# Spreading the maximum products of the last cross attention over each step, and another form of its negation

## The chip, the cores and the metric

The program runs on one core of one Trainium2 chip. The metric is the device time of one execution in microseconds (us). A core has the engines TensorE (PE, with PEld for its weight loads), VectorE (DVE), ScalarE (ACT), GpSimd (POOL) and SyncE (SP, which issues DMAs here). Each runs its own list of instructions in order and waits for the others on semaphores.

## The reference, cut to what matters

The model is a decoder of two layers, each with self attention, cross attention and a feed-forward part. The change touches one stage: the second attention (`a2`) of the second layer's cross block, with 16 heads of 32 channels, 4 batches of 256 queries and a context of 1601 rows.

```python
xn = _ln(x, lnx_g, lnx_b)
yn = _ln(y, lny_g, lny_b)                       # y: the context, (4, 1601, 64)
q = jnp.einsum('bsc,hcd->bhsd', xn, wq)
k = jnp.einsum('btc,hcd->bhtd', yn, wk)
v = jnp.einsum('btc,hcd->bhtd', yn, wv)
a = jax.nn.softmax(jnp.einsum('bhsd,bhtd->bhst', q, k) * D ** (-0.5), axis=-1)
o = jnp.einsum('bhst,bhtd->bhsd', a, v)
```

A softmax needs, for every query and head, the maximum of 1601 scores before the exponentials can be taken.

## The kernel before, in words

The stage is `stage_cross` (tiles named `ta_...` in the trace). It works on 16 groups `s`; a group is one batch and 4 heads. A group is worked in 7 steps `p` (`STEPS`), each of two context tiles of 128 rows; the last step has one tile of 65 rows. The PE computes the scores of a group twice:

- **Maximum products** (`ring`, kind `max`, L1776): 32 bf16 products per group, queries on the partitions, 401 context columns each, into one PSUM bank. The DVE reduces each over its columns (L1861, tile `ta_mxp`). They are made one group ahead: group `s + 1`'s maxima are made beside the work of group `s`. `MAX_AT` gives 6, 6, 5, 5, 5, 5, 0 of them to the steps 0 to 6.
- **Transposed scores** (`transposed_scores`, L1812 and L1816): context on the partitions, four heads side by side in row strips of 32, in fp32; a second small product adds minus the maximum (`ta_shiftT`). The ACT takes the exponential of the whole step in one instruction (`exponent`, L1884, tile `ta_prob`).
- **Value products** (`weigh`, L1832): four heads side by side in column strips of 32; each tile's four products are eight records in the trace. The sums of the probabilities are made by a product with ones: in the steps of `ADDED` (0, 1, 2, 4, 5) the POOL first adds the two tiles (`add`, L1948, outputs `z` and `yT` in the trace) and one set of four products (L1838) follows a step later; in steps 3 and 6 each tile has its own four products with ones.
- **Key and value projections** (`ring`, kinds `key` L1781 and `value` L1789): in steps 0 to 3 an even group projects keys, an odd group values, for two later groups at once. The ACT copies them out (`take`).

Three PSUM banks (0, 1 and 7) form a ring for the maximum products, the projections and the shift. The class `Turns` lists the slots of the ring in the order in which the PE fills them; a slot can be filled once the slot three places before it has been read (`free`). The two banks of a projection follow the step's maximum products in that list, so the second one waits for the reduction of the step's last maximum product but one.

The PE's order in a step before the change is written out in its loop: transposed scores of step `p`; the step's first three maximum products (slot list 0); all value products of the step before; the other maximum products and the projections (slot list 1). So the value products that stand in step `p` are those of step `p - 1`, in step 0 those of the group before's step 6.

At the end of a group's maxima the DVE takes the maximum over the chunks (L1864, tile `ta_mx`), writes its negation in bf16 (L1869, the `high` part of `ta_negm`) and the rest of the negation (L1871, the `low` part). The PE turns both round (L1797, kind `shift`, in step 6), the ACT copies them to `ta_shiftT` (L1902), and the transposed scores of the next group's step 0 wait for that copy.

The program printed here shows the functions that the change touches.

Of the kernel before, what the change touches and what calls it, by code (L numbers as in the profile page):

```python
# [1519 lines left out]
class Turns:  # L1520


    def __init__(self, groups, tiles):
        self.slots = {}
        self.max_at, self.made_at = {}, {}
        self.reads = []
        self.groups = groups
        for s in range(-2, groups):
            for p in range(STEPS):
                late = []  # L1530
                if s % 2 == 0 and s + 2 < groups and p < 4:
                    late += [("key", s + 2, p), ("key", s + 3, p)]
                if s % 2 == 1 and s + 1 < groups and p < 4:
                    late += [("value", s + 1, p), ("value", s + 2, p)]
                if 0 <= s + 1 < groups and p == STEPS - 1:
                    late.append(("shift", s + 1, 0))
                m = [("max", s + 1, n) for n in range(*MAX_AT[p])] if 0 <= s + 1 < groups else []
                early, m = m[0:3], m[3:]
                for when, some in ((0, early), (1, m + late)):
                    self.slots[s, p, when] = some  # L1540
                    for slot in some:
                        self.reads.append(slot)
                        table = self.max_at if slot[0] == "max" else self.made_at
                        table[slot] = len(table)
        self.index = {slot: n for n, slot in enumerate(self.reads)}
# [10 lines left out]
STEPS = 7  # L1556
# [127 lines left out]
def stage_cross(nc, k, name, scale, cT, wk, wv, q, qh, ql, both, out):  # L1684
# [35 lines left out]
    with ExitStack() as ctx:  # L1720
# [28 lines left out]
        with nc.Block() as block:  # L1749
            @block.tensor  # L1750
            def _(pe):
# [65 lines left out]
                                            onesb[r, 0:rows], shiftT[r, s % 2, :], start=False, stop=True)  # L1817
                    ins.then_inc(st_ready.s, 1)

                def weigh(s, p):  # L1820
                    n = s * STEPS + p
                    pe.wait_ge(exp_done.s, exp_done.at(n + 1))
                    if p == 0:
                        pe.wait_ge(taken.s, taken.at(turns.made_at["value", s, 3] + 1))
                        pe.wait_ge(out_read.s, out_read.at(s))
                    for t in tiles_of(p):
                        rows = tile_rows(t)
                        for ones in (False,) if p in ADDED else (False, True):
                            for g in range(G):
                                w = k.ones[0:rows, 0:32] if ones else vs[0:rows, s % 3, t, 32 * g:32 * g + 32]  # L1830
                                o = k.ps[32 * g:32 * g + 32, 6, N * ones:N * ones + N]
                                ins = pe.matmul(o, w, prob[0:rows, n % 3, g, (t % 2) * N:(t % 2 + 1) * N],  # L1832
                                                start=(t == 0 and not ones), stop=(t == KT_CTX - 1), skip_group_check=True)
                    if p - 1 in ADDED:
                        m = sums_made(s, p - 1)
                        pe.wait_ge(added.s, added.at(m))
                        for g in range(G):
                            ins = pe.matmul(k.ps[32 * g:32 * g + 32, 6, N:2 * N], k.ones[:, 0:32], both[m % 2][:, g * N:(g + 1) * N],  # L1838
                                            start=False, stop=False, skip_group_check=True)
                    ins.then_inc(probs_used.s, 1)  # L1840

                for s in range(-2, NS):
                    for p in range(STEPS):
                        if s >= 0:
                            transposed_scores(s, p)
                        for slot in turns.slots[s, p, 0]:
                            ring(slot)
                        if s * STEPS + p > 0:
                            weigh(*divmod(s * STEPS + p - 1, STEPS))
                        for slot in turns.slots[s, p, 1]:  # L1850
                            ring(slot)
                weigh(NS - 1, STEPS - 1)

            @block.vector
            def _(v):
                for s in range(NS):
                    for n in range(32):
                        slot = ("max", s, n)
                        qt, g, c = n // 16, n // 4 % 4, n % 4
                        v.wait_ge(scores.s, scores.at(32 * s + n + 1))  # L1860
                        v.tensor_reduce(mxp[:, qt * G + g, c:c + 1], k.ps[:, turns.bank(slot), 0:401], AX.X,  # L1861
                                        ALU.max).then_inc(scores_read.s, 1)
                    v.wait_ge(scores_read.s, scores_read.at(32 * (s + 1)))
                    v.tensor_reduce(mx[:, :], mxp[:, :, :], AX.X, ALU.max).then_inc(vec.s, 1)  # L1864
                    v.wait_ge(vec.s, vec.at(2 * s + 1))
                    if s > 1:
                        v.wait_ge(made.s, made.at(turns.made_at["shift", s - 2, 0] + 1))
                    high, low = negm[:, s % 2, :, 0], negm[:, s % 2, :, 1]
                    v.tensor_scalar(high, mx[:, :], -1.0, None, ALU.mult).then_inc(vec.s, 1)  # L1869
                    v.wait_ge(vec.s, vec.at(2 * s + 2))  # L1870
                    v.scalar_tensor_tensor(out=low, in0=mx[:, :], scalar=-1.0, in1=high,  # L1871
                                           op0=ALU.mult, op1=ALU.subtract).then_inc(negmax.s, 1)

            @block.scalar
            def _(a):
                def exponent(s, p):
                    n = s * STEPS + p
                    a.wait_ge(st_ready.s, st_ready.at(n + 1))
                    if n > 2:
                        a.wait_ge(probs_used.s, probs_used.at(n - 2))  # L1880
                        a.wait_ge(added.s, added.at(sums_made(*divmod(n - 3, STEPS))))
                    ts = tiles_of(p)
                    rows, w = tile_rows(ts[-1]), len(ts) * N
                    a.activation(prob[0:rows, n % 3, :, 0:w], k.ps[0:rows, 2:6, 0:w], ACT.Exp,  # L1884
                                 scale=scale).then_inc(exp_done.s, 1)

                def take(slot):
                    kind, s, n = slot
                    a.wait_ge(made.s, made.at(turns.made_at[slot] + 1))
                    bank = k.ps[:, turns.bank(slot), :]  # L1890
                    if kind == "key":
                        if n == 0 and s > 3:
                            a.wait_ge(split.s, split.at(2 * (s - 3)))
                        t0, w = CHUNKS[n]
                        ins = a.activation(k32[:, s % 4, t0:t0 + w], bank[:, 0:w], ACT.Copy)
                    elif kind == "value":
                        t0, t1 = 4 * n, min(4 * n + 4, KT_CTX)
                        rows = tile_rows(t1 - 1)
                        ins = a.activation(vs[0:rows, s % 3, t0:t1, :], bank[0:rows, 0:(t1 - t0) * P].rearrange(
                            "p (t c) -> p t c", c=P), ACT.Copy)  # L1900
                    else:
                        ins = a.activation(shiftT[:, s % 2, :], bank[:, 0:N], ACT.Copy)  # L1902
                    ins.then_inc(taken.s, 1)

                def results(s):
                    a.wait_ge(probs_used.s, probs_used.at((s + 1) * STEPS))
                    if s > 1:
                        a.wait_ge(divided.s, divided.at(s - 1))
                    a.activation(sums[:, s % 2, N:2 * N], k.ps[:, 6, N:2 * N], ACT.Ln).then_inc(logged.s, 1)
                    a.activation(sums[:, s % 2, 0:N], k.ps[:, 6, 0:N], ACT.Copy).then_inc(out_read.s, 1)  # L1910
                    a.wait_ge(logged.s, logged.at(s + 1))
                    a.activation(inv[:, s % 2, :], sums[:, s % 2, N:2 * N], ACT.Exp, scale=-1.0).then_inc(inverted.s, 1)

                for s in range(-2, NS):
                    for p in range(STEPS):
                        if s >= 0:
                            exponent(s, p)
                        if s > 0 and p == 0:
                            results(s - 1)
                        for slot in turns.slots[s, p, 1]:  # L1920
                            if slot[0] != "max":
                                take(slot)
                results(NS - 1)
# [1088 lines left out]
```

## Time and profile before

| what | value |
|---|---|
| median of 3 runs | 2300.92 us (2299.53 to 2311.4) |
| profiled execution | 2307.22 us, span 2305.4 us |
| mean granted TensorE clock over the span | 0.865 |
| PE / PEld / DVE / ACT / POOL busy | 1750.2 / 993.8 / 1174.0 / 935.6 / 509.7 us |
| `stage_cross`, maximum products and DVE's reductions | 512 and 512 |

The span is the time from the first to the last instruction of the profiled execution; the rest of its time lies around the program. Busy time of the PE counts records that overlap one another (matmuls are pipelined and their ends are modelled), so distances between starts say more than busy times. A step of the stage runs from the first L1812 record of one step to that of the next.

### The profile page before, as it was taken

The page shows a single profiled execution, that of the slowest core. Times are in us where ns is not written, and L with a number is a line of the kernel's source. Part 1 is how long each engine was busy: PE and PEld are TensorE (multiplying, and loading weights), DVE is VectorE, ACT ScalarE, POOL GpSimd, SP SyncE. Part 2 cuts the span into 40 slices and gives each one's busy share as a digit, 9 for nine tenths or more (in the row PEclk, how much of TensorE's full clock was granted, in tenths as well). Part 3 has the DMA queues.
Part 4 walks back from the last instruction along what each step waited for, and adds up shares of the span by engine and source line. Part 5 has one row for each costly group of instructions (what it writes and reads, how often), then busy time and mean ns, then how long its engine had stood idle before and what let it go on. Part 6 is the DMA issues. An engine that isn't in the chain of part 4 may idle for free. (4 is left out here: it accounts for less than half of the span.)

```text
span 2305.4 us, 42707 instructions
## 1 busy us (share of the span) xinstructions
PE 1750.2 (76%) x16463; PEld 993.8 (43%) x16463; DVE 1174.0 (51%) x2350; ACT 935.6 (41%) x1531; POOL 509.7 (22%) x358
## 2 busy tenths in 40 slices
PE   2772763899997269989995897158888888897498
PEld 1551542333434236643554465124444444444365
DVE  2673673888881333359443483635555554551322
ACT  1441442577773222211453253124555554553133
POOL 2112122000000000027442000013554554442000
PEclk8795885799998579989998798558999998999699
DMA  8414214222200211000000000131211221200010
GB/s 226 116 55 118 61 34 118 41 39 39 39 14 1 97 41 41 27 0 0 1 1 1 1 2 15 33 86 29 51 39 39 51 51 27 52 23 1 19 36 27
DMA packets 110672, 97.72 MB, mean 42 GB/s; under 512 B 20992, under 2 KB 94888, under 8 KB 109992
## 3 DMA queue, kind: packets, MB, share of 16 engines
q1 hardware_dynamic: 110504, 95.40, 16.1%
q8 instruction: 115, 1.88, 0.3%
q14 instruction: 53, 0.43, 0.1%
HBM read 52.87 MB, written 22.74 MB: 33 GB/s over the span
## 5 line engine op out<-in xcount | busy, mean ns | idle before, releaser
L1861 DVE TENSOR_REDUCE ta_mxp<-ps 128x1 f32<-128x401 f32 x512 | 264.4, 569 | 267.1 <-PE ps L1776 264.3
L2280 DVE TENSOR_REDUCE ac_mxp<-ps 128x2 f32<-128x802 f32 x256 | 239.7, 986 | 60.4 <-PE ps L2203 58.6
L2306 ACT ACTIVATE cT<-ps 128x512 f32<-128x512 f32 (+1 forms) x416 | 215.1, 604 | 90.3 <-PE ps L2219 77.4
L1884 ACT ACTIVATE ta_prob<-ps 128x2048 f32<-128x2048 f32 (+1 forms) x112 | 196.5, 1755 | 122.6 <-PE ps L1816 122.6
L2203 PE MATMUL ps<-kflat,ac_qb 48*128 48x401 bf16 x512 | 111.8, 360 | 52.7 <-DMA kflat<-kd 27.8
L1812 PE MATMUL ps<-qxf,ta_k 32*128 32x256 f32 (+1 forms) x1664 | 135.7, 410 | 11.4 <-ACT ta_shiftT L1902 9.2
L1776 PE MATMUL ps<-ta_kb,ta_qb 96*128 96x401 bf16 x512 | 131.1, 356 | 13.0 <-DMA ta_kb<-ta_kh 12.3
L2219 PE MATMUL ps<-ac_qb,kflat 50*128 50x256 bf16 x768 | 124.0, 281 | 12.2 <-ACT cT L2306 4.9
L2552 PE MATMUL ps<-xT,e_wi 128*128 128x512 f32 x256 | 116.2, 609 | 14.8 <-DMA e_wd<-in_e_down 10.3
L1948 POOL TENSOR_TENSOR yT<-ta_prob 128x1024 f32<-128x1024 f32 x40 | 94.1, 2352 | 141.7 <-ACT ta_prob L1884 122.1
L2562 PEld LDWEIGHTS ps<-e_wd,e_hid 128*128 128x128 f32 x1024 | 116.9, 192 | 7.7 <-issue 7.7
L2239 PE MATMUL ps<-cT,vflat 128*32 128x256 f32 (+1 forms) x1664 | 119.3, 403 | 0.5 <-ACT cT L2306 0.5
L1948 POOL TENSOR_TENSOR z<-ta_prob 128x1024 f32<-128x1024 f32 x40 | 94.1, 2353 | 108.5 <-ACT ta_prob L1884 87.3
L1832 PE MATMUL ps<-ta_prob,ta_vs 128*32 128x256 f32 (+1 forms) x1664 | 118.1, 391 | 0.0
L2562 PE MATMUL ps<-e_wd,e_hid 128*128 128x128 f32 x1024 | 116.9, 275 | 0.0
L2609 DVE SCALAR_TENSOR_TENSOR x<-ps,weight,x 128x128 f32<-128x128 f32 x128 | 36.1, 344 | 134.7 <-PE ps L2562 134.7
L1812 PEld LDWEIGHTS ps<-qxf,ta_k 32*128 32x128 f32 (+1 forms) x1664 | 66.8, 186 | 59.1 <-issue 36.9
L675 PE MATMUL ps<-a_kb,a_qb 96*128 96x128 bf16 (+1 forms) x256 | 48.7, 266 | 52.6 <-DMA a_kb<-k 51.6
L1086 POOL TENSOR_TENSOR turned<-turned,fenc 128x512 f32<-128x512 f32 x32 | 40.1, 1264 | 216.9 <-DVE turned L1073 216.8
L2219 PEld LDWEIGHTS ps<-ac_qb,kflat 50*128 50x128 bf16 x768 | 46.7, 96 | 95.3 <-ACT cT L2306 71.5
L2601 DVE TENSOR_TENSOR e_hid<-e_gate,ps 128x512 f32<-128x512 f32 x64 | 43.6, 687 | 83.5 <-ACT e_gate L2578 83.5
L2336 POOL TENSOR_TENSOR oc<-ac_sums,ac_inv 128x512 f32<-128x512 f32 x8 | 10.3, 1292 | 324.0 <-ACT ac_inv L2320 324.0
(325 smaller groups left out, 3401.9 us busy)
## 6 DMA issues: line engine op xcount, KB each, us to landing
ta_kb<-ta_kh SPq DMA_DIRECT2D x128, 100.1 KB
ta_kb<-ta_kl SPq DMA_DIRECT2D x64, 100.1 KB
kflat<-kd SPq DMA_DIRECT2D x32, 150.1 KB
v<-p_vt SPq DMA_DIRECT2D x16, 256.0 KB, 3.2
a_vs<-v SPq DMA_DIRECT2D x32, 128.0 KB, 2.6
e_wi<-in_e_in SPq DMA_DIRECT2D x8, 512.0 KB, 3.5
e_wd<-in_e_down SPq DMA_DIRECT2D x16, 256.0 KB, 3.6
kd<-c_part SPq DMA_DIRECT2D x36, 100.0 KB, 2.3
```

The costliest lines, as they stand in the source:

```text
L1776: pe.matmul(bank[:, 0:401], qb[:, s % 2, g, qt * P:(qt + 1) * P], kb[:, s % 2, g, c * 400:c * 400 + 401], start=True, stop=True).then_inc( ...
L1812: pe.matmul(k.ps[0:rows, 2 + g, (t % 2) * N:(t % 2 + 1) * N], k32[r, s % 4, t * P:t * P + rows], q[r, part(s), cols], start=True, stop=False)
L1832: ins = pe.matmul(o, w, prob[0:rows, n % 3, g, (t % 2) * N:(t % 2 + 1) * N], start=(t == 0 and not ones), stop=(t == KT_CTX - 1), skip_gro ...
L1861: v.tensor_reduce(mxp[:, qt * G + g, c:c + 1], k.ps[:, turns.bank(slot), 0:401], AX.X, ALU.max).then_inc(scores_read.s, 1)
L1884: a.activation(prob[0:rows, n % 3, :, 0:w], k.ps[0:rows, 2:6, 0:w], ACT.Exp, scale=scale).then_inc(exp_done.s, 1)
L1948: g_.tensor_tensor(both[m % 2].rearrange("p (g n) -> p g n", g=G), prob[:, n % 3, :, 0:N], prob[:, n % 3, :, N:2 * N], ALU.add).then_inc(a ...
L2219: ins = pe.matmul(bank[:, t * N:(t + 1) * N], kb[r, s % NB, g // 2, t0:t0 + P], qb[r, s % NB, g // 2, :], start=True, stop=True)
L2239: ins = pe.matmul(k.ps[32 * g:32 * g + 32, 7, c0:c0 + N], vflat[0:rows, a0:a0 + 32], prob[0:rows, slot(s, u), cols:cols + N], start=(t == ...
L2280: v.tensor_reduce(mxp[:, :, j // 4, j % 4], k.ps[:, 2 * (m % 2):2 * (m % 2) + 2, 0:401], AX.X, ALU.max).then_inc(scores_read.s, 1)
L2306: a.activation(prob[0:rows, slot(s, u), :], k.ps[0:rows, 4 + n % 3, :], ACT.Exp, scale=scale).then_inc(exp_done.s, 1)
L2552: ins = pe.matmul(k.ps[:, 2 * n + u % 2, :], wi[:, par, n * F + f * P:n * F + (f + 1) * P], rhs, start=True, stop=True)
L2562: ins = pe.matmul(k.ps[:, 4 + c, t * P:(t + 1) * P], hid[:, f, (c * 4 + t) * P:(c * 4 + t + 1) * P], wd[:, par, f * C:(f + 1) * C], start= ...
```

## The change: slots in five lists, value products in three pieces, a negation with two inputs

The slot lists of a step become five. With 5 maximum products in a step the lists hold 1, 1, 1, 1, 1 of them, with 6 they hold 2, 1, 1, 1, 1; the projections stay behind the last one. The value products of a step are issued in pieces: tile 0, tile 1, and the POOL's added sums. The PE's order in a step becomes: transposed scores, list 0, piece 0, list 1, piece 1, list 2, piece 2, list 3, list 4. A piece that has nothing to do (the second tile of step 6; the sums behind steps 0 and 4) issues nothing. The order of the slots in the ring is the same as before, and so are all semaphore counts. The negation `-1 * mx` becomes `-2 * mx + mx`, by an instruction that reads `mx` twice.

```diff
-                early, m = m[0:3], m[3:]
-                for when, some in ((0, early), (1, m + late)):
+                first = len(m) - 4
+                for when, some in ((0, m[0:first]), (1, m[first:first + 1]), (2, m[first + 1:first + 2]),
+                                   (3, m[first + 2:first + 3]), (4, m[first + 3:] + late)):
...
-                def weigh(s, p):
+                def weigh(s, p, piece):
                     n = s * STEPS + p
-                    pe.wait_ge(exp_done.s, exp_done.at(n + 1))
-                    if p == 0:
-                        pe.wait_ge(taken.s, taken.at(turns.made_at["value", s, 3] + 1))
-                        pe.wait_ge(out_read.s, out_read.at(s))
-                    for t in tiles_of(p):
+                    if piece == 0:
+                        pe.wait_ge(exp_done.s, exp_done.at(n + 1))
+                        if p == 0:
+                            pe.wait_ge(taken.s, taken.at(turns.made_at["value", s, 3] + 1))
+                            pe.wait_ge(out_read.s, out_read.at(s))
+                    for t in tiles_of(p)[piece:piece + 1]:
...
+                        if t == tiles_of(p)[-1] and p - 1 not in ADDED:
+                            ins.then_inc(probs_used.s, 1)
-                    if p - 1 in ADDED:
+                    if piece == 2 and p - 1 in ADDED:
...
-                    ins.then_inc(probs_used.s, 1)
+                        ins.then_inc(probs_used.s, 1)
...
-                        for slot in turns.slots[s, p, 0]:
-                            ring(slot)
-                        if s * STEPS + p > 0:
-                            weigh(*divmod(s * STEPS + p - 1, STEPS))
-                        for slot in turns.slots[s, p, 1]:
-                            ring(slot)
-                weigh(NS - 1, STEPS - 1)
+                        for when in range(5):
+                            for slot in turns.slots[s, p, when]:
+                                ring(slot)
+                            if s * STEPS + p > 0 and when < 3:
+                                weigh(*divmod(s * STEPS + p - 1, STEPS), when)
+                for piece in range(3):
+                    weigh(NS - 1, STEPS - 1, piece)
...
-                    v.tensor_scalar(high, mx[:, :], -1.0, None, ALU.mult).then_inc(vec.s, 1)
+                    v.scalar_tensor_tensor(out=high, in0=mx[:, :], scalar=-2.0, in1=mx[:, :],
+                                           op0=ALU.mult, op1=ALU.add).then_inc(vec.s, 1)
...
-                        for slot in turns.slots[s, p, 1]:
+                        for slot in turns.slots[s, p, 4]:
                             if slot[0] != "max":
                                 take(slot)
```

## Rows read from the trace of the kernel before

**Rows 1.** Busy time by stretch: window, PE, PEld, DVE, ACT, POOL busy, granted clock, DMA.
```profile
1700.00:1800.00 100.00, 87.68 (x1167) 43.17 (x1164) 54.26 (x105) 51.76 (x57) 51.02 (x24) 1.00 0.19 43
1900.00:2000.00 100.00, 88.81 (x1094) 43.23 (x1095) 49.41 (x96) 48.87 (x55) 46.26 (x22) 0.93 0.14 33
```

**Rows 2.** Timeline of PE, steps 0 to 2 of an even group: start, length, line, count.
```profile
1700.71 0.64 PE L1832 MATMUL ps<-ta_prob,ta_vs 65*32 65x256 f32 x8
1702.14 0.69 PE L1776 MATMUL ps<-ta_kb,ta_qb 96*128 96x401 bf16 x3
1703.73 0.94 PE L1781 MATMUL ps<-cT,wc 64*128 64x401 f32 x4 [0.90 <-DVE ta_mxp L1861]
1704.60 0.71 PE L1812 MATMUL ps<-qxf,ta_k 32*128 32x256 f32 x8
...
1706.53 1.07 PE L1832 MATMUL ps<-ta_prob,ta_vs 128*32 128x256 f32 x16
1707.53 0.70 PE L1776 MATMUL ps<-ta_kb,ta_qb 96*128 96x401 bf16 x3
1709.12 0.94 PE L1781 MATMUL ps<-cT,wc 64*128 64x400 f32 x4 [0.89 <-DVE ta_mxp L1861]
1709.99 0.71 PE L1812 MATMUL ps<-qxf,ta_k 32*128 32x256 f32 x8
...
1711.29 0.69 PE L1776 MATMUL ps<-ta_kb,ta_qb 96*128 96x401 bf16 x3
1711.91 1.07 PE L1832 MATMUL ps<-ta_prob,ta_vs 128*32 128x256 f32 x16
1712.80 0.61 PE L1838 MATMUL ps<-yT,ones 128*32 128x256 f32 x8
1713.35 0.52 PE L1776 MATMUL ps<-ta_kb,ta_qb 96*128 96x401 bf16 x2
1714.45 0.94 PE L1781 MATMUL ps<-cT,wc 64*128 64x400 f32 x4 [0.59 <-DVE ta_mxp L1861]
```

**Rows 3.** Timeline of DVE beside them, its reductions of the maximum products.
```profile
1702.53 1.54 DVE L1861 TENSOR_REDUCE ta_mxp<-ps 128x1 f32<-128x401 f32 x3 [0.52 <-PE ps L1776]
1706.29 3.16 DVE L1861 TENSOR_REDUCE ta_mxp<-ps 128x1 f32<-128x401 f32 x6 [2.23 <-PE ps L1776]
1713.73 1.06 DVE L1861 TENSOR_REDUCE ta_mxp<-ps 128x1 f32<-128x401 f32 x2 [0.51 <-PE ps L1776]
```

**Rows 4.** Timeline of all engines, end of that group: steps 5 and 6.
```profile
1726.73 1.88 ACT L1884 ACTIVATE ta_prob<-ps 128x2048 f32<-128x2048 f32 x1 [2.79 <-PE ps L1816]
...
1728.24 0.52 PE L1776 MATMUL ps<-ta_kb,ta_qb 96*128 96x401 bf16 x2
1728.69 2.37 POOL L1948 TENSOR_TENSOR yT<-ta_prob 128x1024 f32<-128x1024 f32 x1 [0.45 <-ACT ta_prob L1884]
1728.69 0.66 PE L1812 MATMUL ps<-qxf,ta_k 32*65 32x256 f32 x8
...
1729.94 1.16 DVE L1869 TENSOR_SCALAR ta_negm<-ta_mx 128x8 bf16<-128x8 f32 x1
1730.28 0.61 PE L1838 MATMUL ps<-z,ones 128*32 128x256 f32 x8
1731.13 0.19 DVE L1871 SCALAR_TENSOR_TENSOR ta_negm<-ta_mx,ta_negm 128x8 bf16<-128x8 f32 x1
1731.47 0.30 PE L1797 MATMUL ps<-identb,ta_negm 128*32 128x128 bf16 x8 [0.57 <-DVE ta_negm L1871]
```

**Rows 5.** Instructions by tile, the negation here and in another stage: ns min/median/max.
```profile
L1450 DVE TENSOR_SCALAR ta_negm<-ta_mx x16: 184/186/186, 1304.5 to 1389.9; 128x8 bf16<-128x8 f32 x16
...
L1869 DVE TENSOR_SCALAR ta_negm<-ta_mx x16: 185/1156/1157, 1560.2 to 2064.9; 128x8 bf16<-128x8 f32 x16
```

**Rows 6.** A DVE sum of two SBUF inputs in another stage: one line's durations.
```profile
L1064 DVE TENSOR_TENSOR k<-turned x11: 679/1375/1744, 1059.0 to 1091.0; 128x512 f32<-128x512 f32 x11
```

**Rows 7.** Timeline of that stage, POOL and DVE.
```profile
1022.74 1.27 POOL L1086 TENSOR_TENSOR turned<-turned,fenc 128x512 f32<-128x512 f32 x1 [1.56 <-DVE turned L1073]
1023.17 1.38 DVE L1064 TENSOR_TENSOR q<-turned 128x512 f32<-128x512 f32 x1
```

## The prediction

> **What bounds the kernel now.** I read the page first: 40 slices show where the PE is nearly full, and the stage with the `ta_` tiles is one such stretch. The chain of waits that ended last covers only the end of the kernel, so the stage has to be read by itself. The busy times by stretch [rows 1] say that PE is 88 of 100 us busy there at a granted clock of 1.00 (the 2.4 GHz level), DVE 54, ACT 52, POOL 51: whoever lengthens PE's own list pays, unless PE waits at that place anyway. The timelines [rows 2 to 4] then show the steps, and the reader is to see two kinds of hole. First, PE loses about 0.1 us at each change between kinds of product. Second, it waits for DVE at two places: before the projections of steps 0 to 3, and before the turning of the negated maximum at the end of a group.
>
> **The price of a change of kind.** Three maximum products take 0.62 us from their first start to the next value product (1711.29 to 1711.91), two take 0.45 up to the next transposed score (1728.24 to 1728.69) [rows 2, 4]: 0.17 per product, and 0.45 - 2 x 0.17 = 0.11 us over for the change. Two tiles of value products take 0.89 (1711.91 to 1712.80), so 0.445 for a set of four; the set of sums takes 0.55 up to the next maximum product [rows 2], 0.105 over. It isn't a wait for a semaphore: each maximum product carries its own wait for its bank, and inside a run of them no gap stands. So each extra place where value products are cut open by a maximum product costs 0.11 + 0.105 = 0.215 us of PE. The trace has no lone maximum product between two value products. The bounds are nothing (the gap hides behind the neighbours' streams) and 0.43 (a lone product pays it double); I take 0.215, since runs of two and of three show the same price.
>
> **The change part by part.** Times are counted from a step's first maximum product, which stays where it is behind the transposed scores.
>
> Step 2 before [rows 2]: three products, value products from 0.62, products 4 and 5 at 2.06, projection at 3.16 (1714.45 - 1711.29). The projection's second bank is that of product 4, whose reduction begins 0.38 after the product (1713.35, 1713.73) and ends 0.56 later (two take 1.06 [rows 3], at a pitch of 0.50); the projection follows 0.16 after that. After: product 1; piece 0 at 0.28; product 2 at 0.83; piece 1 at 1.11; product 3 at 1.66; piece 2 at 1.94; product 4 at 2.49. Product 4 still stands behind the last piece. DVE has long been idle when it comes, so the whole chain moves: the projection starts 0.43 later, and the wait for DVE is as long as before. Two extra cuts, plus 0.43. Step 3 has the same form: plus 0.43. Step 4 has no projection and its value products are twice as long, but also two extra cuts with nothing to hide them: plus 0.43.
>
> Step 1 (six products; no sums piece). Before, DVE is fed continuously: six reductions in 3.16 [rows 3], pitch 0.52, and the projection at 3.21 (1709.12 - 1705.91, the first product standing 0.62 before 1706.53) waits for the fifth. After: products 1, 2; piece 0 at 0.45; product 3 at 1.00; piece 1 at 1.28; products 4, 5, 6 from 1.83. DVE now runs dry after product 3 (ends 1.98), takes up product 4 at 2.21, ends product 5 at 3.29, and the projection starts 0.16 later, at 3.45: plus 0.24.
>
> Step 0 (six products; one tile and its ones, no piece 1, then sums). Before, products 4 to 6 at 2.05 and the projection at 3.64 (1702.14, 1703.73 [rows 2]). After: products 1, 2; piece 0 at 0.45, two sets, so product 3 at 1.45, product 4 at 1.62; sums at 1.90; products 5, 6 at 2.45. DVE begins product 3 at 1.83, product 4 at 2.35, product 5 at 2.87, ends at 3.43; the projection at 3.59: minus 0.05. This is the one place where the spreading brings what DVE was late with.
>
> Steps 5 and 6. Step 5 has one extra cut, 0.215 on PE. But the end of the group hangs on another chain [rows 4]: the exponential of step 5 (ends 1728.61) releases POOL's add (1728.69 to 1731.06), DVE's negation ends at 1731.10, its rest at 1731.32, and PE turns it at 1731.47, while its own sums would have let it at 1730.28 + 0.55 = 1730.83. That exponential hangs on step 5's transposed scores, ahead of the cut, so the chain stays and the 0.64 us of slack swallows the 0.215. If that cover were gone, 0.215 x 15 = 3 us.
>
> The negation takes 1.156 us in the median here and 0.186 in a stage where POOL has nothing beside it; the one short case here (0.185) is the first, before any add [rows 5]. It ends 0.04 after POOL does [rows 4]: it waits for POOL. Does the new form wait too? No row shows it in this form beside POOL. The nearest is a DVE sum whose two inputs both lie in SBUF: alone 0.679, beside POOL 1.375 [rows 6], begun at 1023.17 and ended 0.54 after POOL's end at 1024.01 [rows 7]. The new form reads `mx` from SBUF as both inputs, so I take it as waiting for the same end: 0 saved. The other bound is 0.186: DVE would then begin the negation later than now (products 3 to 5 come together, the last reduction ends at 1.66 + 0.38 + 2 x 0.52 + 0.56 = 3.64 after the first product against 0.38 + 4 x 0.52 + 0.56 = 3.02), at 1729.94 + 0.62 = 1730.56, end both parts at 1730.99 and let PE turn at 1731.14, against its own 1730.83 + 0.215 = 1731.05. That saves 0.33 per group, 5 us over 15 groups.
>
> The Trainium skill, SBUF — State Buffer, section Who interferes with whom, says that a DVE instruction with two SBUF inputs contends with a GpSimd instruction that reads SBUF, whatever its performance mode. By that rule the change of form gives nothing, and the waiting sum agrees with it. The Trainium skill, VectorE: DVE Perf Modes, section Mode 2×_2P, puts only the old form, which has a single source, into the mode with both ports; who reads that alone would expect the 0.33.
>
> Nothing else moves: reductions, copies of projections, POOL's adds and SP's loads keep their order, and the later `probs_used` is needed two steps on.
>
> **The sum.** A group: -0.05 + 0.24 + 3 x 0.43 = 1.48. Groups 1 to 13 have it: 19.2. Group 0 has no value products in its step 0: 1.53. Group 14 has no projections, PE alone sets its steps: 2 x 0.215 + 3 x 0.43 = 1.72. Group 15 has no maximum products, and before group 0 there are no value products: nothing. Together 22.5 us. On the profiled execution (2307.22, its span 2305.4) that is 2329.7. That execution lies 6.3 above the median; its window 1900 to 2000 stood at 0.93 [rows 1], some 14 us at the lower level of 1.2 GHz, worth up to 7. So I add to the median: 2300.9 + 22.5 = 2323.4.
>
> **The rivals.**
> - The negation is freed (5 us less): 2318. For it: the wait seen is that of another form. Against: the waiting two-input sum.
> - The cuts are dearer: at 0.43 each the sum doubles, 2346; or PE, with more holes, falls to 1.2 GHz more often, at up to 7 us a time. For: no row has a lone product. Against: equal prices in runs of two and three, and a clock of 1.00 in spite of waits of 0.59 to 0.90 us in most steps [rows 1, 2].
> - The cuts half hidden, and the negation freed: 11 - 5, 2307: within 0.5%, which is about what a measurement of this kernel can tell from no change.
> - Faster: PE prepares the next kind while the last one streams, so a lone product costs its 0.17 only. The point of decision is a price of some 0.03 per cut. Then step 0's projection comes about 0.3 earlier (product 5 at 2.02, its reduction ends 3.21), steps 1 to 4 stay, and with the negation freed too the turning comes 0.64 earlier: 0.94 x 15 = 14 us, 2287. For it: weight loads do run beside matmuls within one kind (PEld 43 us busy beside PE's 88 [rows 1]). Against: every change of kind shows the 0.1. The Trainium skill, TensorE: Matmul & The Clock Gate, section Step-by-step: what each phase is for, says that PE pulls weight loads ahead of running matmuls; by that rule the gaps could close, and the rows shown don't bear it out between kinds.
>
> **How the numbers follow.** Forecast 2323 with 60 in 100, negation freed 15, dearer 10, half hidden 9, faster 6. Faster by over 0.5%: 0.06; within: 0.09; slower: 0.85. The range 2310 to 2340 takes in the first two, part of the dearer case and one or two lower-clock stretches.
>
> **What would show it.** Steps 2 to 4 0.4 longer each, step 1 by 0.24, step 0 about even, 5 and 6 together unchanged; the 0.59 wait before projections still there; the negation still near a microsecond (0.5 to 0.6, as it begins later) and ended with POOL's add. The prediction fails if lone products start without a gap, if the projections of steps 2 and 3 come no later than 3.2 us behind the first maximum product, or if steps 5 and 6 together change by more than 0.2 us.

## The result and the profile after

The changed kernel takes 2329.02 us in the median of 4 runs (2328.09 to 2333.96), the kernel before 2304.4 us (2299.53 to 2311.4): 24.6 us more, a ratio of 1.0109 with an interval of 1.0075 to 1.0142. The forecast was 2323, with a loss of 22.5.

The profiled executions differ by less, 2326.3 against 2305.4 us of span. That is the clock: the execution before ran part of this stage at the lower level [rows 1], the one after did not, as its busy times by stretch show (window, then PE, PEld, DVE, ACT, POOL busy, granted clock, DMA share, GB/s). In the execution before, the first two steps of the group at 1934.14 were together 5.3 us longer than the like at the 2.4 GHz level, and its last group 1.6:

```profile
1700.00:1800.00 100.00, 89.29 (x1107) 38.88 (x1098) 52.66 (x102) 48.98 (x54) 44.07 (x22) 1.00 0.14 33
1900.00:2000.00 100.00, 89.88 (x1133) 39.89 (x1129) 52.08 (x100) 48.71 (x54) 49.12 (x23) 1.00 0.19 44
```

In the first window PE issues fewer matmul records than before (1107 against 1167 [rows 1], as its groups are longer) and looks no less busy: busy time is a poor witness here, distances between starts a good one. The timeline of PE of the changed kernel, steps 0, 1 and 2 of the even group whose steps stand in [rows 2]:

```profile
1709.36 0.52 PE L1777 MATMUL ps<-ta_kb,ta_qb 96*128 96x401 bf16 x2
1709.81 0.64 PE L1842 MATMUL ps<-z,ones 128*32 128x256 f32 x8
1710.38 0.52 PE L1777 MATMUL ps<-ta_kb,ta_qb 96*128 96x401 bf16 x2
1711.48 0.94 PE L1782 MATMUL ps<-cT,wc 64*128 64x401 f32 x4 [0.59 <-DVE ta_mxp L1865]
1712.35 0.71 PE L1813 MATMUL ps<-qxf,ta_k 32*128 32x256 f32 x8
...
1715.52 0.69 PE L1777 MATMUL ps<-ta_kb,ta_qb 96*128 96x401 bf16 x3
1717.10 0.94 PE L1782 MATMUL ps<-cT,wc 64*128 64x400 f32 x4 [0.90 <-DVE ta_mxp L1865]
1717.98 0.71 PE L1813 MATMUL ps<-qxf,ta_k 32*128 32x256 f32 x8
...
1719.28 0.34 PE L1777 MATMUL ps<-ta_kb,ta_qb 96*128 96x401 bf16 x1
1719.55 0.64 PE L1834 MATMUL ps<-ta_prob,ta_vs 128*32 128x256 f32 x8
1720.13 0.34 PE L1777 MATMUL ps<-ta_kb,ta_qb 96*128 96x401 bf16 x1
1720.40 0.64 PE L1834 MATMUL ps<-ta_prob,ta_vs 128*32 128x256 f32 x8
1720.97 0.34 PE L1777 MATMUL ps<-ta_kb,ta_qb 96*128 96x401 bf16 x1
1721.25 0.64 PE L1842 MATMUL ps<-yT,ones 128*32 128x256 f32 x8
1721.82 0.52 PE L1777 MATMUL ps<-ta_kb,ta_qb 96*128 96x401 bf16 x2
1722.92 0.94 PE L1782 MATMUL ps<-cT,wc 64*128 64x400 f32 x4 [0.59 <-DVE ta_mxp L1865]
1723.80 0.71 PE L1813 MATMUL ps<-qxf,ta_k 32*128 32x256 f32 x8
```

Read step 2 from 1719.28. A lone maximum product starts, 0.27 later value products, 0.57 or 0.58 later the next lone product: 0.17 of product and 0.445 of value products leave 0.10 at the first side and 0.13 at the second. The last two products start at 2.54 (2.06 before), the projection at 3.64 (3.16 before), and the wait in front of it is 0.59 as before. The order was spread, the wait was not shortened. Step 2 takes 5.82 (1717.98 to 1723.80), before 5.33 (1709.99 to 1715.32). Steps 0 and 1 are 5.75 and 5.62, before 5.82 and 5.39.

The timeline of DVE beside it (compare [rows 3]):

```profile
1709.74 2.08 DVE L1865 TENSOR_REDUCE ta_mxp<-ps 128x1 f32<-128x401 f32 x4 [0.39 <-PE ps L1777]
1714.04 1.59 DVE L1865 TENSOR_REDUCE ta_mxp<-ps 128x1 f32<-128x401 f32 x3 [2.22 <-PE ps L1777]
1715.90 1.54 DVE L1865 TENSOR_REDUCE ta_mxp<-ps 128x1 f32<-128x401 f32 x3 [0.27 <-PE ps L1777]
...
1722.20 1.06 DVE L1865 TENSOR_REDUCE ta_mxp<-ps 128x1 f32<-128x401 f32 x2 [0.27 <-PE ps L1777]
```

In step 1 the run of six reductions is broken by a hole of 0.27 that did not stand there before; step 2's last two begin 0.38 behind their first product (1721.82, 1722.20), as before. The end of the group, timeline of all engines of the changed kernel (compare [rows 4]; this group is the one ahead):

```profile
1702.95 2.36 POOL L1953 TENSOR_TENSOR z<-ta_prob 128x1024 f32<-128x1024 f32 x1 [2.80 <-ACT ta_prob L1889]
...
1704.75 0.61 DVE L1873 SCALAR_TENSOR_TENSOR ta_negm<-ta_mx 128x8 bf16<-128x8 f32 x1
...
1705.40 0.19 DVE L1876 SCALAR_TENSOR_TENSOR ta_negm<-ta_mx,ta_negm 128x8 bf16<-128x8 f32 x1
...
1705.74 0.29 PE L1798 MATMUL ps<-identb,ta_negm 128*32 128x128 bf16 x8 [0.33 <-DVE ta_negm L1876]
```

POOL's add ends at 1705.31, the negation in its new form at 1705.36. The instructions by tile (ns min/median/max) say it for all 16 groups, to be held against [rows 5]:

```profile
L1873 DVE SCALAR_TENSOR_TENSOR ta_negm<-ta_mx x16: 193/604/610, 1561.6 to 2086.1; 128x8 bf16<-128x8 f32 x16
```

### The profile page after: what moved, and what is told of

Read it like the earlier page. It is cut to its first block and busy times, and to the rows that moved or that the text cites. A ratio compares the mean times of both kernels' runs of the same rounds, so it can differ in the third digit from the quotient of the medians.

```text
span 2326.3 us, 42707 instructions
## 1 busy us (share of the span) xinstructions
PE 1775.6 (76%) x16463; PEld 979.3 (42%) x16463; DVE 1175.8 (51%) x2350; ACT 935.3 (40%) x1531; POOL 508.8 (22%) x358
## 5 line engine op out<-in xcount | busy, mean ns | idle before, releaser
L1865 DVE TENSOR_REDUCE ta_mxp<-ps 128x1 f32<-128x401 f32 x512 | 275.5, 571 | 283.4 <-PE ps L1777 283.0
L1777 PE MATMUL ps<-ta_kb,ta_qb 96*128 96x401 bf16 x512 | 152.3, 354 | 12.8 <-DMA ta_kb<-ta_kh 12.2
L2224 PE MATMUL ps<-ac_qb,kflat 50*128 50x256 bf16 x768 | 123.9, 281 | 12.3 <-ACT cT L2311 4.9
L1834 PE MATMUL ps<-ta_prob,ta_vs 128*32 128x256 f32 (+1 forms) x1664 | 128.7, 390 | 0.0
L1777 PEld LDWEIGHTS ps<-ta_kb,ta_qb 96*128 96x128 bf16 x512 | 38.9, 98 | 149.0 <-issue 116.0
```

The costliest lines, as they stand in the source:

```text
L1777: pe.matmul(bank[:, 0:401], qb[:, s % 2, g, qt * P:(qt + 1) * P], kb[:, s % 2, g, c * 400:c * 400 + 401], start=True, stop=True).then_inc( ...
L2224: ins = pe.matmul(bank[:, t * N:(t + 1) * N], kb[r, s % NB, g // 2, t0:t0 + P], qb[r, s % NB, g // 2, :], start=True, stop=True)
```

## The experiments

**The two parts apart.** The first kernel is the one before with the new negation alone.

```
-                    v.tensor_scalar(high, mx[:, :], -1.0, None, ALU.mult)...
+                    v.scalar_tensor_tensor(out=high, in0=mx[:, :], scalar=-2.0, in1=mx[:, :], op0=ALU.mult, op1=ALU.add)...
```

> The kernel before with the new negation alone. Theory (a DVE instruction with two SBUF inputs waits for POOL's add as the old form does): the negation keeps its median near 1.16 us, ends within 0.1 us of the add, steps keep their lengths, time within 2 us of before. Rival (the form is freed): negation 0.19 us, PE turns the maximum 0.64 us earlier in 15 groups, about 10 us faster.

Measured: 2306.33 us in the median of 10 runs against 2305.43 of 20 before, ratio 0.9998 (0.9975 to 1.002). Its instructions by tile, and then its timeline at the end of a group:

```profile
L1869 DVE SCALAR_TENSOR_TENSOR ta_negm<-ta_mx x16: 193/1165/1166, 1560.8 to 2060.4; 128x8 bf16<-128x8 f32 x16
```
```profile
1729.24 2.37 POOL L1949 TENSOR_TENSOR yT<-ta_prob 128x1024 f32<-128x1024 f32 x1 [0.45 <-ACT ta_prob L1885]
...
1730.49 1.17 DVE L1869 SCALAR_TENSOR_TENSOR ta_negm<-ta_mx 128x8 bf16<-128x8 f32 x1
```

The new form takes 1.165 us where the old one took 1.156, and ends at 1731.66, POOL's add at 1731.61. It takes as long as the old one did and ends with the add as that did; the rival is out. The one short case, 0.193, is again the first, ahead of any add. The Trainium skill, SBUF — State Buffer, section Who interferes with whom, says that a DVE instruction with two SBUF inputs contends with a GpSimd instruction that reads SBUF. The run agrees: the new form ends 0.05 us behind the add.

The second kernel is the changed one with the old negation put back.

> The changed kernel with the old negation put back. Theory: the spreading is the whole loss, so 22 to 26 us slower than the kernel before, and the old negation takes about 0.6 us, as the new form does in the changed kernel. Rival (the new form gave something back that the spreading hid): some 5 us slower than the changed kernel, so 30 us slower than before.

Measured: 2329.07 us (5 runs), ratio 1.0094 (1.0062 to 1.0126), as the changed kernel. Its negation, in the old form, takes what the new one takes there:

```profile
L1873 DVE TENSOR_SCALAR ta_negm<-ta_mx x16: 184/598/604, 1561.5 to 2087.7; 128x8 bf16<-128x8 f32 x16
```

So the spreading is the whole loss, and the negation went from 1.16 to 0.6 only because it begins later under the same add.

**The price of a cut by itself.** The spread order in step 4 alone, where no projection waits; elsewhere the order before.

```
+                if p != 4:
+                    cuts = ((0, m[0:3]), (1, []), (2, []), (3, []), (4, m[3:] + late))
```

> The kernel before, with the spread order in step 4 alone, where no projection stands. Two extra cuts per group. Theory (each cut costs two changes between kinds of product, about 0.24 us with PE never waiting): step 4 goes from 4.67 to about 5.15 us, the other steps stay; about 7 us slower. Rival (the loss is in waits for DVE, which step 4 does not have): step 4 stays at 4.67.

The timeline of PE in its step 4:

```profile
1725.98 0.34 PE L1780 MATMUL ps<-ta_kb,ta_qb 96*128 96x401 bf16 x1
...
1727.26 0.34 PE L1780 MATMUL ps<-ta_kb,ta_qb 96*128 96x401 bf16 x1
...
1728.53 0.34 PE L1780 MATMUL ps<-ta_kb,ta_qb 96*128 96x401 bf16 x1
...
1729.38 0.52 PE L1780 MATMUL ps<-ta_kb,ta_qb 96*128 96x401 bf16 x2
1729.82 0.71 PE L1816 MATMUL ps<-qxf,ta_k 32*128 32x256 f32 x8
```

Step 4 runs from 1724.67 to 1729.82, 5.15 us instead of 4.67; every other step has its old length to 0.01 us (the first group apart, and the steps that the kernel before ran at the lower clock or in which it waited for its keys). Two cuts cost 0.48, or 0.24 each, with DVE nowhere late. It was run once, at 2309.66; 0.48 in 15 groups is 7.2, which one run does not settle, but the steps do.

**What the negation waits for.** The kernel before, with POOL's add of step 5 held back.

```
+                    if p == 5 and s + 1 < NS:
+                        g_.wait_ge(negmax.s, negmax.at(s + 2))
```

> The kernel before, old negation, but POOL's add of step 5 waits until both parts of the next group's negation are written. Theory (POOL's add is what the negation waits for): negation 0.19 us in all groups, turning at PE's own pace 0.64 us earlier in 15 groups, about 9.6 us faster. Rival (the long negation has another cause): it stays at 1.16 us, and the time stays.

Measured: 2294.33 us against 2305.43, ratio 0.9942 (0.992 to 0.9964). Its negation:

```profile
L1869 DVE TENSOR_SCALAR ta_negm<-ta_mx x16: 184/186/188, 1560.7 to 2053.0; 128x8 bf16<-128x8 f32 x16
```

All 16 are short now: it was POOL's add, shown by taking the add away from beside it. Step 6 falls from 3.65 to 2.89, by 0.76 and not by the 0.64 expected: the turning follows the sums after 0.43, not 0.55. Not foreseen was what comes late next, as the timeline of PE at the head of an odd group shows:

```profile
1662.03 0.61 PE L1838 MATMUL ps<-z,ones 128*32 128x256 f32 x8
1662.46 0.29 PE L1797 MATMUL ps<-identb,ta_negm 128*32 128x128 bf16 x8
...
1665.57 0.68 PE L1776 MATMUL ps<-ta_kb,ta_qb 96*128 96x401 bf16 x3 [0.87 <-DMA ta_kb<-ta_kh]
```

The first maximum product of that group waits 0.87 us for its keys. Such waits take 3.5 us back over the odd groups (their step 0 is 6.34 to 7.04 in five of seven, 6.04 before). So the steps account for 15 x 0.76 - 3.5 = 7.9 us; the medians differ by 11.1, and where the rest comes from is not shown.

The same hold in the changed kernel:

> The changed kernel, with POOL's add of step 5 held until the next group's negation is written. Theory (in the changed kernel the chain over POOL's add still sets the end of a group and covers step 5's extra cut): negation 0.19 us, step 6 falls from 3.41 to about 2.9, step 5 stays at 3.62, some 6 to 8 us faster than the changed kernel, 17 us slower than before; steps 5 and 6 together are then 0.25 longer than in the kernel before with the same hold (6.26). Rival (the chain is gone already): step 6 stays at 3.4.

Measured: 2322.69 us against 2303.03 of the kernel before, ratio 1.0076 (1.0053 to 1.01): 19.7 us slower, where 17 was expected. Step 6 takes 3.00 (3.41 in the changed kernel), step 5 still 3.62, together 6.62 against 6.26 in the kernel before with the same hold. So the slack that had hidden step 5's cut was POOL's add; without it 0.36 shows, 0.25 of it step 5's; the other 0.11 is in step 6, where the turning starts 0.54 behind the sums instead of 0.43, since DVE's last reductions come later. The odd groups' step 0 is 5.97 again but for one: that a longer group gives the loads their time is argued from these lengths, no run tests it.

**What the projections wait for.** The kernel before, with the sums' product (L1838) moved behind the step's last maximum product wherever a projection follows; the ring's order is the same.

```
+                            if not held:
+                                weigh(*before, True)
                         for slot in turns.slots[s, p, 1]:
                             ring(slot)
+                        if s * STEPS + p > 0 and held:
+                            weigh(*before, True)
```

> The kernel before; only the product of the added sums is moved: in steps with projections it stands behind the step's last maximum products, between them and the projection. Theory (what the projection waits for is the reduction of the last maximum product but one, and that is late because the product stands behind all value products): the last products come 0.43 earlier in steps 0, 2 and 3, the sums fill the wait for DVE, these steps are 0.43 shorter each, step 1 (no sums) stays: about 17 us faster, in spite of one more change of kind per step. Rival (the wait belongs to DVE's pace or to the ring): the steps keep their lengths or grow by 0.1.

Measured: 2286.84 us against 2303.03, ratio 0.9917 (0.9889 to 0.9944). The timelines of PE and then of DVE in its step 2:

```profile
1708.67 1.07 PE L1833 MATMUL ps<-ta_prob,ta_vs 128*32 128x256 f32 x16
1709.67 0.52 PE L1776 MATMUL ps<-ta_kb,ta_qb 96*128 96x401 bf16 x2
1710.12 0.64 PE L1841 MATMUL ps<-yT,ones 128*32 128x256 f32 x8
1710.78 0.94 PE L1781 MATMUL ps<-cT,wc 64*128 64x400 f32 x4
1711.65 0.71 PE L1812 MATMUL ps<-qxf,ta_k 32*128 32x256 f32 x8
```
```profile
1708.43 2.68 DVE L1873 TENSOR_REDUCE ta_mxp<-ps 128x1 f32<-128x401 f32 x5 [2.22 <-PE ps L1776]
```

The wait in front of step 2's projection (0.59 before) is gone from the timeline: the sums run in it, DVE's five reductions are one run, and steps 0, 2 and 3 are each 0.43 or 0.44 shorter (5.38, 4.90, 4.90), step 1 unchanged at 5.38. The projection still starts 1.1 us behind the fourth product (1709.67, 1710.78; before 1713.35, 1714.45), so its start still follows that product's reduction; only PE has work meanwhile. In step 0, 0.32 of the wait of 0.90 is left. This is the change's aim reached the other way round: with value work moved behind the last maximum products, not maximum products moved between value work.

**Both gains together**, and then with SP loading both copies of the keys' high part ahead of the low part (`((kh, 0, 1), (kh, 2, 1), (kl, 1, 2))`):

> The moved sums together with POOL's held add, old negation. Theory (two separate waits): the gains add, step 6 at 2.89 and steps 0, 2, 3 shorter by 0.43; about 25 to 28 us faster, less the waits for the key loads at the head of odd groups that the held add alone showed (some 3.5 us in all). Rival (the key loads become the bound): the head of odd groups gets longer by more than 1 us each, and the gain stops near 20 us.

> As the kernel with moved sums and held add, and SP issues both copies of the keys' high part ahead of the low part. Theory (the waits at the head of odd groups are for the last of these loads, which stood behind the low part that POOL makes 3 us later): the loads land some 0.7 us earlier, most of the 3.5 us comes back, so 1 to 4 us faster than without. Rival (the loads are bound by the DMA engines): no difference.

Measured: 2277.49 us (ratio 0.9876, 0.9838 to 0.9913) and 2276.61 us (0.9883, 0.9837 to 0.9928), against 2303.03. The gains add, and both kernels beat the one before and the changed one. The waits of the maximum products for their keys, from the instructions of that line (us in all, times), first without, then with the new order of loads:

```profile
  DMA ta_kb<-ta_kh: 14.7, 6
```
```profile
  DMA ta_kb<-ta_kl: 12.7, 4
```

The longest of them, 12.2 and 11.4 us, is the one at the start of the stage, which the kernel before has too (12.1 of its 12.3). The rest falls from 2.5 us in five waits to 1.3 in three, and the odd groups' step 0 adds up to 1.0 us less, where most of 3.5 was expected back. The times don't tell the two kernels apart; that the order of loads helps rests on these waits alone, in one trace of each, and in one of the odd groups step 0 was 0.09 longer.

## Why the prediction was right

**The price of a change of kind** was right in place and a little small: 0.24 per cut instead of 0.215. The missing 0.025 is at the entry: the first set of value products behind a change takes about 0.455, a set in the middle of a run 0.43, and a piece now begins behind a change each time. The case that only cuts step 4 shows the price by itself, and the rivals of hidden, of free and of doubled cuts are out. Too wide was the premise that every change of kind has this price: the turning was given 0.55 behind the start of the sums and takes 0.43, so the slack that covers step 5's cut was 0.76, not 0.64. No term of the sum hangs on that.

**The steps.** Forecast and measured: step 0 -0.05 and -0.07; step 1 +0.24 and +0.24; steps 2 to 4 +0.43 and +0.48 or 0.49 each; steps 5 and 6 together 0 and +0.01 (5: +0.25, 6: -0.24). A full group grew by 1.62 (odd 33.71 to 35.33, even 33.55 to 35.18), forecast 1.48. With 13 full groups, group 0 (+1.81) and group 14 (+1.92) that is 24.8 us; the medians say 24.6.

**The wait for DVE stayed**, as argued: the fourth product of a step of five still stands behind the last piece, so its reduction is as late as before, plus the cuts. The moved sums show the cause by turning it round: with the product 0.43 earlier in its step the projection came as much earlier.

**The cover of step 5** was named rightly: POOL's add. With the add held, it is gone and the cut shows.

**The negation** gives nothing in the new form, in either order. That step stood on a sum of two SBUF inputs in another stage [rows 6, 7]; the kernel with the new form alone bears it out in this form. The two also agree in size: that sum takes 0.68 alone and ends 0.54 behind POOL, the new negation takes 0.19 alone and ends 0.05 behind, so both end 0.14 earlier than if they began at POOL's end. The forecast for a freed negation (0.33 a group in the changed kernel) can be held against the held add there, which gave 0.41.

**The rest of the size.** The forecast lies 2329.0 - 2323.4 = 5.6 us too low: 2.1 of it (24.6 - 22.5) are the dearer cuts, mostly their entries, and 3.5 the base, as the median of the kernel before was 2300.92 in the runs that the forecast went by and 2304.4 with the one made beside the changed kernel. That shift of the base, larger than the error of the loss, no working could have foreseen.

## What to carry to other kernels

Before work is interleaved more finely on TensorE, read from start-to-start distances what a change from one kind of product to another costs there, and count the changes; here nine cuts made a group 1.62 us longer, and the one wait in front of a projection that they shortened was step 0's (0.90 to 0.59), which left that step 0.07 shorter. A wait behind the last of several feeding products is filled by moving other work behind that product, not by pulling earlier ones apart. And an instruction that is long only in some executions is to be looked at beside what other engines run at that time: here its form did not matter (1.156 and 1.165 us), POOL's add beside it did (0.186 without).

## What the runs showed of the hardware that was not expected

The price belongs to the shape of the tile on the array, as far as the pairs in these traces go, and not to the number format: the turning of the negated maximum (bf16, `128*32`) follows the sums (f32, `128*32`) after 0.43, with no gap (1662.03, 1662.46 above), while between `96*128` and `128*32` about 0.1 is lost each way. No run changed the shape or the format alone, so this is a reading of pairs and not a test. The Trainium skill, TensorEngine Tiling (Array Packing), section Key Properties, says that a change of tiling mode drains TensorE. The traces agree so far as they go: they show 0.10 to 0.12 us lost at one such change at the 2.4 GHz level, not what is done in it.
